# Front stages of a two-layer graph network on one core: deeper software pipelining, split fp32r products, and all source-ordered row scatters issued ahead of the layer 2 output scatters

### What does this kernel compute?

```python
def gat_conv(h, src, dst, W, al, ar, residual):
    H, D = al.shape                                   # 4, 64
    feat = (h @ W).reshape(N, H, D)
    el = jnp.sum(feat * al, axis=-1)
    er = jnp.sum(feat * ar, axis=-1)
    e = jax.nn.leaky_relu(el[src] + er[dst], NEG_SLOPE)
    ex = jnp.exp(e - segment_max(e, dst)[dst])
    a = ex / segment_sum(ex, dst)[dst]
    rst = segment_sum(feat[src] * a[:, :, None], dst)
    if residual:
        rst = rst + h.reshape(N, H, D)
    return jax.nn.elu(rst).reshape(N, H * D)
...
h = jnp.maximum(_layernorm(x), 0.0)
h = gat_conv(h, src, dst, W1, al1, ar1, residual=False)
x = x + gat_conv(h, src, dst, W2, al2, ar2, residual=True)
h = jnp.maximum(_layernorm(x), 0.0)
messages = relu([h[src], h[dst], edge_attr] @ mW1 + mb1) @ mW2 + mb2
aggregated = segment_sum(messages, src)
x = x + relu([h, aggregated] @ uW1 + ub1) @ uW2 + ub2 + h
```

### Which lines change?

In the first loop, statistics, root, scale, transposes, evacuation and product of a tile are spread over more steps, roots and positions are made for two tiles at a time, and the transposed rows have two PSUM banks. The products with W1 and W2 are now three fp32r products of high and low parts (the parts are made by ScalarE and VectorE) in the place of one fp32 product. The key row of a tile is picked by two fp16 products from transposed keys, where a diagonal matrix was made by ScalarE before. The loop has LEAD 7 and a ring of 16 rows. In layer 1 the pair is transposed and evacuated as a whole and the lags are longer. All 98 scatters of source-ordered rows are issued before the first output scatter of layer 2 (40 before).

```diff
-RING = 18
+RING = 16
 XRING = 8
-LEAD = 10
+LEAD = 7
 COPIES = 20
+assert RING % 2 == 0
 STAGED = 512
...
-            norm_at = {28 + 7 * k: k for k in range(LEAD)}
+            norm_at = {28 + 9 * k: k for k in range(LEAD)}
...
                     def invert_root(t):
-                        dve.wait_ge(root_made, t + 1)
-                        if t >= 2:
-                            dve.wait_ge(normed, t - 1)
-                        dve.reciprocal(rstd[:, t % 2, :], sd[:, t % 2, :])
+                        a = t % 4
+                        dve.wait_ge(root_made, t // 2 + 1)
+                        if t >= 4:
+                            dve.wait_ge(normed, t - 2)
+                        dve.reciprocal(rstd[:, a:a + 2, :], sd[:, a:a + 2, :])
 
                     def shift(t):
-                        dve.scalar_tensor_tensor(nmr[:, t % 2, :], mv[:, t % 2, :, 0], -1.0, rstd[:, t % 2, :],
+                        a = t % 4
+                        dve.scalar_tensor_tensor(nmr[:, a:a + 2, :], mv[:, a:a + 2, :, 0], -1.0, rstd[:, a:a + 2, :],
                                                  ALU.mult, ALU.mult).then_inc(scale_made, 1)
+
+                    def low_h(t):
+                        s = t % 2
+                        dve.wait_ge(hi_made, t + 1)
+                        dve.scalar_tensor_tensor(hT[1][:, s, :, :, :].rearrange("p q k e -> p (q k e)"), hT_ps[s][:, :], 0.0,
+                                                 hT[0][:, s, :, :, :].rearrange("p q k e -> p (q k e)").bitcast(F32),
+                                                 ALU.max, ALU.subtract).then_inc(lo_made, 1)
...
+                        first_slot = t % RING
+                        dve.tensor_copy(row[:, first_slot:first_slot + 2, OWN:OWN + 2], keyf[:, :, t:t + 2].rearrange("p k t -> p t k"))
+                        dve.tensor_tensor(place[:, t:t + 2], bw[:, t % 4:t % 4 + 2, 0], bw[:, t % 4:t % 4 + 2, 1], ALU.add).then_inc(placed, 2)
+
+                    def norm_step(T, between, after):
+                        if T % 2 == 1 and 0 <= T - 3 < TILES:
+                            invert_root(T - 3)
+                        if T < TILES:
+                            stats(T)
+                        between()
+                        dve.drain()
+                        if T % 2 == 1 and 0 <= T - 3 < TILES:
+                            shift(T - 3)
+                        if T < TILES:
+                            join_stats(T)
+                        after()
...
+                            for full, parts in ((w1a, w1s), (w1r, w1rs), (w2a, w2s)):
+                                dve.tensor_copy(parts[0][:, :, :], full[:, :, :])
+                            dve.drain()
+                            for full, parts in ((w1a, w1s), (w1r, w1rs), (w2a, w2s)):
+                                dve.tensor_tensor(parts[1][:, :, :], full[:, :, :], parts[0][:, :, :].bitcast(F32), ALU.subtract)
...
+                    for T in range(LEAD, TILES + LEAD + 4):
+                        r = T - LEAD - 2
+
+                        def rank_and_low():
+                            if 0 <= r < TILES:
+                                counts(r)
+                            if 0 <= T - 7 < TILES:
+                                low_h(T - 7)
+                            if T - LEAD < TILES:
+                                src_onehot(T - LEAD)
+
+                        def put_pair():
+                            if 0 <= r < TILES and r % 2 == 1:
+                                put(r - 1)
+
+                        norm_step(T, rank_and_low, put_pair)
...
-                    for T in range(TILES + LEAD):
+                    for T in range(TILES + LEAD + 4):
+                        if 0 <= T - 9 < TILES:
+                            evac_f(T - 9)
                         if 0 <= T - LEAD < TILES:
                             rank(T - LEAD)
-                        if 3 <= T <= TILES + 2:
-                            evac_f(T - 3)
-                        if 1 <= T <= TILES:
-                            apply(T - 1)
-                        if T < TILES:
-                            root(T)
-                        if 1 <= T <= TILES:
-                            evac_h(T - 1)
+                        if 0 <= T - 4 < TILES:
+                            apply(T - 4)
+                        if T % 2 == 0 and 0 <= T - 2 < TILES:
+                            root(T - 2)
+                        if 0 <= T - 6 < TILES:
+                            high_h(T - 6)
 
                 @block.tensor
...
                         pe.wait_ge(normed, t + 1)
-                        if t >= 1:
-                            pe.wait_ge(hT_made, t)
+                        if t >= 2:
+                            pe.wait_ge(lo_made, t - 1)
                         for q in range(2):
                             for k in range(KD):
-                                mm = pe.transpose(hT_ps[:, (q * KD + k) * P:(q * KD + k + 1) * P],
+                                mm = pe.transpose(hT_ps[t % 2][:, (q * KD + k) * P:(q * KD + k + 1) * P],
                                                   xn[:, t % 2, q, k * P:(k + 1) * P], ident[:, :])
                         mm.then_inc(turned, 1)
 
                     def products(t):
+                        s = t % 2
                         if t == 0:
                             pe.wait_ge(wa_made, 1)
-                        pe.wait_ge(hT_made, t + 1)
+                            pe.wait_ge(keyT_made, 1)
+                        pe.wait_ge(lo_made, t + 1)
                         if t >= 1:
                             pe.wait_ge(f_made, t)
-                        for k in range(KD):
-                            pe.matmul(F_ps[:, 0:FROW], hT[:, 0, k, :], w1a[:, k, :], start=(k == 0), stop=False, skip_group_check=True)
-                        for k in range(KD):
-                            mm = pe.matmul(F_ps[:, SC:SC + HEADS], hT[:, 1, k, :], w1r[:, k, :], start=False,
-                                           stop=(k == KD - 1), skip_group_check=True)
+                        for w_part, h_part in PARTS:
+                            for k in range(KD):
+                                pe.matmul(F_ps[:, 0:FROW], hT[h_part][:, s, 0, k, :], w1s[w_part][:, k, :],
+                                          start=((w_part, h_part) == PARTS[0] and k == 0), stop=False, skip_group_check=True)
+                        for w_part, h_part in PARTS:
+                            for k in range(KD):
+                                mm = pe.matmul(F_ps[:, SC:SC + HEADS], hT[h_part][:, s, 1, k, :], w1rs[w_part][:, k, :], start=False,
+                                               stop=((w_part, h_part) == PARTS[-1] and k == KD - 1), skip_group_check=True)
                         mm.then_inc(f_summed, 1)
...
-                        pe.wait_ge(diag_made, t + 1)
-                        pe.matmul(keyrow_ps[s], ones[:, :], diag[:, s, :], start=True, stop=True).then_inc(picked, 1)
+                        if t >= 1:
+                            pe.wait_ge(tile_read, t)
+                        for part in range(2):
+                            mm = pe.matmul(keyrow_ps[s], ident16[0:TILES, t:t + 1].to_broadcast([TILES, P]), keyT[:, 0, part, :],
+                                           start=(part == 0), stop=(part == 1))
+                        mm.then_inc(picked, 1)
+
...
+                    def norm_part(T):
+                        if 0 <= T - 5 < TILES:
+                            turn(T - 5)
+                        if 0 <= T - 8 < TILES:
+                            products(T - 8)
...
-                    staged(PAIRS, (store_f2, 6), (store_h, 4), (load_f, 0))
+                    staged(PAIRS, (store_f2, 12), (store_h, 6), (load_f, 0))
...
-                    EARLY = 40
+                    EARLY = TILES
...
+                    def low_h(G_):
+                        s = G_ % 2
+                        dve.wait_ge(hi_made, G_ + 1)
+                        dve.tensor_tensor(hT[1][:, s, :, :].rearrange("p j e -> p (j e)"), hT_ps[s][:, :],
+                                          hT[0][:, s, :, :].rearrange("p j e -> p (j e)").bitcast(F32), ALU.subtract).then_inc(lo_made, 1)
+
+                    for T in range(PAIRS + 9):
                         if T < PAIRS:
                             weigh(T, lambda t: fring[:, (t // 2) % FR, t % 2, :], lambda: f_gate(T), val_made)
                         if 1 <= T <= PAIRS:
                             add_even(T - 1)
-                        if 2 <= T < PAIRS + 2:
-                            elu(T - 2)
-                        if 5 <= T:
-                            copy_er(T - 5)
+                        if 3 <= T < PAIRS + 3:
+                            elu(T - 3)
+                        if 6 <= T < PAIRS + 6:
+                            low_h(T - 6)
+                        if 9 <= T:
+                            copy_er(T - 9)
                         dve.drain()
```

(112 more changed lines are left out.)

132 lines of the change are left out of this document (55 added, 77 removed).

### What does the profiler show before the change?

One profiled execution on the slowest core, in us unless ns is written; L12 is line 12 of the kernel. 1 busy time (PEld: TensorE's weight loads), 2 busy tenths in 40 slices (PEclk: granted clock), 3 DMA queues, 4 the chain that ended last, 5 costly groups with the idle time before them and its releaser, 6 DMA issues. The chain is left out here.

```text
span 3653.6 us, 57723 instructions
## 1 busy us (share of the span) xinstructions
PE 2855.5 (78%) x17421; PEld 2450.4 (67%) x17421; DVE 2503.0 (69%) x7238; ACT 1647.2 (45%) x3649; POOL 1553.3 (43%) x1490
## 2 busy tenths in 40 slices
PE   6666666654667800039999999999999999999999
PEld 3555554532444500039999998899999999999998
DVE  7333333336667997846666665888888889888887
ACT  3333333323445622224444443555555555555554
POOL 4333333317305767542333230544444444444443
PEclk8777777766889955569999999999999999999999
DMA  4444444323557734422222221333333333333332
GB/s 109 152 154 148 151 141 146 114 47 95 156 156 114 80 95 148 155 70 77 82 82 78 74 87 52 98 92 93 93 96 92 91 93 94 94 91 91 94 93 69
DMA packets 304795, 378.00 MB, mean 103 GB/s; under 512 B 100598, under 2 KB 242138, under 8 KB 303398
## 3 DMA queue, kind: packets, MB, share of 16 engines
q1 hardware_dynamic: 230870, 250.81, 22.4%
q0 software_dynamic: 73808, 125.88, 13.6%
HBM read 314.89 MB, written 194.32 MB: 139 GB/s over the span
## 5 line engine op out<-in xcount | busy, mean ns | idle before, releaser
L1726 POOL DMA_INDIRECT u_gb<-GS,u_idx x391 | 392.9, 1005 | 777.2 <-ACT u_gb L1816 710.4
L1884 PE MATMUL u_O_ps<-low,u_uT_hi 128*128 128x256 f32 x3128 | 429.2, 279 | 0.0
L1863 PE MATMUL u_U_ps<-low,u_hT_hi 128*128 128x512 f32 x1564 | 429.1, 396 | 0.0
L1884 PEld LDWEIGHTS u_O_ps<-low,u_uT_hi 128*128 128x128 f32 x3128 | 392.8, 188 | 0.0
L1447 POOL DMA_INDIRECT m_xin<-Xfull,m_idx x196 | 199.8, 1019 | 423.1 <-ACT m_xn L1568 359.8
L1836 ACT ACTIVATE u_xn<-u_xt,u_nmr,u_rstd 128x256 f32<-128x256 f32 x391 | 214.1, 594 | 333.5 <-DVE u_nmr L1766 331.2
L1863 PEld LDWEIGHTS u_U_ps<-low,u_hT_hi 128*128 128x128 f32 x1564 | 294.4, 188 | 71.1
L358 DVE SCALAR_TENSOR_TENSOR f_junk<-ps_a_pick,a_dst_hi 128x391 f32<-128x391 f32 x98 | 55.5, 566 | 387.3 <-PE ps_a_rank L543 387.3
L1784 DVE SCALAR_TENSOR_TENSOR u_uT_lo<-u_uT_ps,u_uT_hi 128x512 fp32r<-128x512 f32 x391 | 252.0, 686 | 88.5 <-ACT u_uT_hi L1842 84.9
L511 PE MATMUL ps_a_hT<-ident,a_xn 128*128 128x128 f32 x392 | 94.6, 386 | 249.8 <-ACT a_xn L451 249.8
L1842 ACT ACTIVATE u_uT_hi<-u_uT_ps 128x512 fp32r<-128x512 f32 x391 | 212.5, 596 | 154.3 <-PE u_uT_ps L1874 148.9
(11 more groups left out here) (351 smaller groups left out, 7349.7 us busy)
## 6 DMA issues: line engine op xcount, KB each, us to landing
Xfull<-in_x SPq DMA_DIRECT2D x20, 2500.0 KB, 10.2
u_xt<-Xfull SPq DMA_DIRECT2D x195, 256.0 KB
out_dram<-u_ot SPq DMA_DIRECT2D x195, 256.0 KB, 2.8
GS<-m_gs SPq DMA_DIRECT2D x49, 512.0 KB, 4.4
F<-b_high SPq DMA_DIRECT2D x49, 260.0 KB, 3.0
b_fring<-by_dst SPq DMA_DIRECT2D x49, 256.0 KB, 3.6
H<-b_h SPq DMA_DIRECT2D x49, 256.0 KB, 3.1
b_fring<-H SPq DMA_DIRECT2D x49, 256.0 KB, 2.8
```

The source lines that it names most:

```text
L1726: pool.indirect_dma_start(out=gb[:, s, j, :], out_offset=None, in_=GS, in_offset=bass.IndirectOffsetOnAxis(ap=idx[:, s, j:j + 1], axis=0), ...
L1863: mm = pe.matmul(U_ps[j][:, :], hT[h_part][:, k, j * P:(j + 1) * P], uw1[w_part][:, k, :], start=((w_part, h_part) == PARTS[0] and k == 0) ...
L1884: mm = pe.matmul(O_ps[:, j * D:(j + 1) * D], uT[u_part][:, j, m, :], uw2[w_part][:, m, :], start=((w_part, u_part) == PARTS[0] and m == 0) ...
```

### How long did it take before?

| | before |
|---|---|
| median of 3 runs | 3,653.1 us (3,651.22 to 3,660.03) |
| profiled execution | 3,655.3 us, its span 3,653.6 us |
| busy share of the span | TensorE 78%, VectorE 69%, ScalarE 45%, GpSimd 43% |
| 350 to 400 us, first loop | TensorE 33.72, VectorE 15.04, ScalarE 19.69, GpSimd 18.44 us of 50; granted clock 0.70; DMA share 0.50 |
| 400 to 450 us, first loop | TensorE 31.00 us of 50; granted clock 0.74; DMA share 0.35 |
| 1,000 to 1,050 us, layer 1 loop | TensorE 32.42, VectorE 30.79, ScalarE 23.05 us of 50; granted clock 0.85; DMA share 0.52 |
| 1,200 to 1,250 us, ranking by source | TensorE 43.58, VectorE 45.06, GpSimd 38.05 us of 50; granted clock 1.00 |
| 1,400 to 1,450 us, layer 2 loop | TensorE 0, VectorE 34.61, GpSimd 39.34 us of 50 |
| mean of one, last stage, clock 1.00 | fp32r product of 128x256 columns (L1884) 279 ns, its weight load 188 ns, transpose (L1874) 273 ns |

### What did the forecast say?

The prediction took a chain of waits to bound the old first loop and TensorE the new first loop. First loop -158, layer 1 -22, layer 2 +35 and weight splitting +3 sum to -142 us: 3,510 us, between 3,430 and 3,600.

### Faster or slower?

| | before | after |
|---|---|---|
| median | 3,652.8 us (4 runs) | 3,396.4 us (4 runs, 3,394.8 to 3,412.7) |
| profiled execution, its span | 3,655.3, 3,653.6 us | 3,397.8, 3,396.1 us |

The account below looks back on a forecast made before the run.

Parts of the forecast that it names:

- ring of waits: First loop: engines hand one tile round in nearly one step each, 7.84 us a tile; spreading over eight steps frees it.
- TensorE as the next bound: After the change, TensorE needs 5.2 us a tile in the first loop and about 4.7 us a pair in layer 1.
- First loop: 88 steps of 7.84 us, 690 us, become 95 steps of 5.6 us with stalls, 532 us: -158 us.
- The clock: First loop: the granted clock rises from near 0.72 to 1.0, where TensorE needs 5.2 us a tile.
- a clock stuck at 0.72: First loop: 7.2 us a tile, 684 us, nothing gained; kernel about 3,700 us. Slower by over 0.3%: chance 0.07.
- Layer 1: Layer 1 loop: 5.14 us a pair falls to about 4.7, over 49 pairs: -22 us.
- Layer 2: Layer 2 loop: scatters issued first stall VectorE about 45 us, up to 16 us regained: +30 to +40, say +35 us.
- The sum: Whole kernel: -142 us in all; faster by over 0.3% given chance 0.90.
- The range: Whole kernel: between 3,430 and 3,600 us, around a predicted 3,510 us.

### Why the kernel gained more than was forecast

**The main cause, and what of it was foreseen.** The prediction said that the first loop, over 98 tiles, was bound by a ring of waits between engines that handed one tile round in nearly one step each, and that the longer lags would free it. That holds, and the main cause of the gain is the new schedule. With whole fp32 products and the old key row put back, so that only the new schedule and the early scatters were left of the change, the kernel took 3,356.5 us against 3,396.4 with all of it and 3,652.8 before. So the split products and the new way of making the key row give nothing of the gain. In the trace the ring is seen at the first VectorE instruction of a rank, which waited 387.3 us for TensorE in the old kernel and waits 3.0 us in the new one. The old kernel's page (busy us, mean ns of one, idle us and its ender):

```profile
L1884 PE MATMUL u_O_ps<-low,u_uT_hi 128*128 128x256 f32 x3128 | 429.2, 279 | 0.0
...
L358 DVE SCALAR_TENSOR_TENSOR f_junk<-ps_a_pick,a_dst_hi 128x391 f32<-128x391 f32 x98 | 55.5, 566 | 387.3 <-PE ps_a_rank L543 387.3
```

**The step that failed: TensorE as the next bound, by the price of a matmul.** The prediction took 279 ns for an fp32r product and 273 ns for a transpose, summed them to a TensorE need of 5.2 us a tile and 4.7 us a pair of layer 1, and made TensorE the bound of both loops. (For a pair its own prices give 12 x 279 + 4 x 273 ns = 4.4 us, and so -34 us for layer 1 in the place of -22; it gives no reason for the 4.7.) TensorE needed 3.0 us a tile and 2.17 us a pair and was the bound of neither: the first loop ran at 4.95 us, held by GpSimd and by the copy of x, and layer 1 at 4.01 us, held by VectorE. 279 ns is the mean from start to end of one, and they overlap. The same row has 429.2 us busy for 3,128 products, 137 ns each, half the price. The Trainium skill (Perfetto Trace Analysis, Identifying the Most-Contended Engine) warns that matmuls are pipelined and that their busy share is a poor measure of headroom. The trace agrees that they overlap, 279 ns against 137; what misled here was the sum of single durations, and busy time over count fits: in layer 1 twelve products at 137 ns and four transposes at 202.7 us / 1,564 = 130 ns make 2.16 us a pair, and TensorE was busy 27.10 of 50 us at 4.01 us a pair, 2.17 us.

**First loop: -238 us, forecast -158.** The forecast set 88 old steps of 7.84 us, 690 us, against 95 new steps of 5.6 us, 532 us. The old loop took 718.1 us from first to last rank, 28 us more: the forecast left out the ten closing steps, in which tiles are only ranked and which took 45.5 us, and set the others some 17 us too high. The new one took 480.5 us, 4.95 us a step, 51 us less. That 4.95 is as near to 5.6 as it is was luck, for two errors work against each other: the TensorE need was put too high, and the copy of x, which adds 1.24 us a tile, was not thought of. TensorE is not its bound: with the copy of x moved out of the loop the step fell to 3.71 us at a clock of 1.00, with TensorE busy 161 of 200 us.

**What bounds the new first loop.** GpSimd, and while x is copied the landing of its own scatters. SyncE issues a piece of 2.5 MB for every four tiles, and the small transfers that GpSimd issues just behind it land late. First VectorE in the new kernel, 257.8 to 264 us (start, duration, idle and its ender), then four of GpSimd's issues from 250 to 265 us, then SyncE's issues of the copy from 240 to 300 us, merged:

```profile
257.82 0.18 DVE L355 RECIPROCAL a_rstd<-a_sd 128x4 f32<-128x4 f32 x1
262.23 0.43 DVE L340 BATCH_NORM_STATS2 a_st<-a_xs 128x6 f32<-128x256 f32 x1 [4.23 <-DMA a_xs<-in_x,a_idx]
263.58 0.43 DVE L342 BATCH_NORM_STATS2 a_st<-a_row 128x6 f32<-128x256 f32 x1 [0.93 <-DMA a_row<-in_x,a_idx]
263.93 0.55 DVE L376 SCALAR_TENSOR_TENSOR f_junk<-ps_a_pick,a_onehots 128x391 f32<-128x391 f32 x1
```

```profile
250.81 0.97 POOL L298 DMA_INDIRECT a_xs<-in_x,a_idx  x1 [0.31 <-issue]
...
253.33 1.00 POOL L309 DMA_INDIRECT by_dst<-a_row,a_place  x1 [0.30 <-issue]
...
257.16 1.00 POOL L309 DMA_INDIRECT by_dst<-a_row,a_place  x1 [0.30 <-issue]
264.80 0.97 POOL L298 DMA_INDIRECT a_xs<-in_x,a_idx  x1 [6.63 <-issue]
```

```profile
250.39 41.62 SPq L265 DMA_DIRECT2D Xfull<-in_x  x3
```

A piece goes out at 250.39 us. The gather of tile 45 is issued 0.42 us behind it, and VectorE stands idle for 4.23 us until its rows are there, 11.4 us after the issue. GpSimd itself waits 6.63 us before the gather of tile 47. By the program this gather needs two things: tile 39 normalised, which was done 10.5 us before, and the scatter of tile 31 landed, whose slot of the ring of 16 it takes. That scatter was issued at 253.33 us, behind the piece and only one tile earlier. So each tile leaves the landing of a scatter some 5 us, and behind a piece it takes 11.

It is the same in every round. From tile 30 to tile 80 the new kernel took 5.41 us a tile: GpSimd's issues with their short gaps 3.76, and 13 long waits before a gather, 82.5 us in all, 1.65 a tile. At the end of each of the 13 the scatter in question was 10.4 to 12.4 us old, and the tile that had to be normalised had been done for 8 us or more. In these 50 tiles GpSimd had no other wait longer than 0.5 us. In the old kernel the same gathers waited 30 us for scatters that were 9 to 12 us old, but GpSimd had time to spare there (its row scatters waited 271.8 us for ScalarE between 120 and 700 us), and gathers of source rows were issued 37.5 us before VectorE read them (median), where it is now 8.0.

With the same bytes in 100 pieces the step fell to 4.25 us and the kernel to 3,331.0 us; from tile 30 to tile 80 GpSimd's long waits were 39.0 us, 0.78 a tile. The Trainium skill (DMA: Bandwidth & Descriptors, Issuing engines are not separate DMA queues) states that transfers of all issuing engines run on the same 16 DMA engines and interleave; the trace agrees, since a copy issued by SyncE delays gathers and scatters issued by GpSimd. Without any copy in the loop the long waits are gone (1.0 us in the same 50 tiles), and GpSimd's three indirect issues of 1.26 us a tile are all that is left: 3.71 us a step, in a single run. This is also why whole fp32 products and the old key row left the loop as long as it was, 478.0 and 476.9 us: neither touches GpSimd.

**The clock.** It was forecast to rise to 1.0, and a clock stuck at 0.72 was the strongest way to a slower kernel, on the ground that 5.2 us of TensorE at full clock is 7.2 us at 0.72. The clock stayed at 0.79 between 150 and 500 us, 0.72 before (a mean over spells at its two levels, 1.2 and 2.4 GHz), and the loop gained all the same. The need itself was overstated: without the copy, TensorE was busy 161.35 us for 53 tiles, 3.0 us a tile.

**Layer 1: -52 us, forecast -22.** From the first to the last ELU 48 pairs took 192.5 us, before 244.7 us. The bound is VectorE, busy 47.60 of 50 us; the forecast had TensorE. In the old kernel VectorE often waited there for the rows that it weighs, here from 900 to 1,100 us (us in total, times, longest):

```profile
DVE b_val L1004 <- DMA b_fring<-by_dst: 75.5, 38, 3.3
```

SyncE issues these loads in order behind stores of earlier pairs, and the change lets the stores lag by 12 and 6 pairs in the place of 6 and 4. In the new kernel no such wait is listed from 640 to 800 us. That the longer lags of the stores did it is likely and was not tried alone. Taking the low part away from VectorE brought it to 158.7 us, 3.31 us a pair: the split products that the change brings cost 34 us here. With them gone the whole kernel is 38 us faster.

**Layer 2: +37.6 us, forecast +35.** All 98 row scatters ahead of the output scatters let VectorE fill the four slots and then stall once for 53.8 us, and save the 15.9 us of short waits. With 40 ahead, as before, the stretch returned to 288.0 us and the kernel to 3,361.8 us. This step held in mechanism, and in size within 3 us; the stall had been put at 45 us.

**The sum.** -241.8 - 51.5 + 37.6 - 1.8 is -257.5 us by the two profiles, against -142. Some 80 us of the difference lie in the first loop, 28 of them in the old steps that were miscounted, and 30 in layer 1. The rest of both came of taking TensorE for the bound at about twice its price. The range, down to 3,430 us, ended 34 us above the measured time.

**What stays open.** The lags, the double buffers and the pairing of roots and places were not tried one by one, so which of them opened the ring of waits is not shown. That GpSimd waits for its scatters is read from the program and from times; a ring in which a slot is taken again two or three tiles after its scatter, and not one, was not tried. By the waits above it could give back up to 1.65 us a tile, an estimate, as long as the late gathers do not hold VectorE in their place.

### What carries over to other kernels?

Price a matmul by busy time over count, not by the mean of one, before calling TensorE a bound. Groups overlap each other too, so take the busy time of a whole line or stretch and do not add its rows: here 32.5, 25.8 and 25.3 us were 64.2 us together. When a loop is held by a ring of waits, lengthen the lags first and ask which engine or transfer is next: here a bulk copy that had been harmless, and VectorE. In a ring of slots, leave the transfer that empties a slot the time of its slowest landing, not of its usual one. Cut a bulk copy that shares a loop with small transfers into small pieces, and put early no work that holds up the slots of a later loop.

### What was not expected of the hardware?

- Three fp32r parts saved TensorE little against the fp32 product in their place: 1.70 against 1.92 us a pair of tiles in layer 1, with a granted clock of 1.00 in both. With 4 columns they cost more: 0.80 against 0.56 us a tile in the first loop, at 0.78 and 0.82.
- A copy of 51 MB that cost the old loop no wait of VectorE cost the faster loop 1.24 us a tile (4.95 against 3.71), by holding the landing of small scatters at 10 to 12 us where 5 were left for it. A fifth of the piece size gave back 0.70 us of that.
- Moved beside the gathers of the ranking by source, the same copy brought the DMA share to 1.00 and VectorE's wait for those gathers to 134.3 us.
- An indirect DMA cost GpSimd 1.26 us of issue, 0.97 of it shown as busy.
